# Attention and experts on 8 cores: score rows in two 64-row halves, masks in 64x128 tiles, one reordered program

**Profile.** How to read it: one execution, slowest core, us unless ns; L and a number is a source line. 1 busy time by engine, 2 the same in 40 slices (tenths; PEclk the granted TensorE clock), 3 DMA queues, 4 the chain that set the end, 5 groups by cost and what they waited for, 6 DMA issues and landing times.

```text
span 106.3 us, 2366 instructions; the slowest of 8 cores (103.3 to 106.3 us)
## 1 busy us (share of the span) xinstructions
PE 85.9 (81%) x943; PEld 58.0 (55%) x943; DVE 67.0 (63%) x181; ACT 42.6 (40%) x95; POOL 25.6 (24%) x25
## 2 busy tenths in 40 slices
PE   2992000999990099999999999999999999999980
PEld 2992000749970055585565464675655656685770
DVE  1379999327957032508668859779499788604732
ACT  5046000229741002222424456527355373759710
POOL 6999996000000002221442500000000000000130
PEclk9999955559997555559999999999999999999998
DMA  2869889400034444454300000000000000000001
GB/s 68 184 107 157 138 278 400 177 9 3 0 39 104 96 101 91 92 103 96 99 25 0 3 0 6 0 0 6 0 0 6 0 0 6 0 0 9 0 0 49
DMA packets 4682, 6.52 MB, mean 61 GB/s; under 512 B 704, under 2 KB 2880, under 8 KB 4672
## 3 DMA queue, kind: packets, MB, share of 16 engines
q1 hardware_dynamic: 4672, 6.38, 25.6%
HBM read 4.28 MB, written 0.13 MB: 42 GB/s over the span
## 4 chain that ended last, share of the span: by engine, by line
PE 64%; DVE 19%; DMA 8%; SPq 3%; ACT 2%; issue 1%; DVEq 0%
PE ps L821 12%; PE ps L782 11%; DVE xn L532 10%; PE ps L850 9%; PE ps L867 9%; PE ps L794 8%; DMA rows<-terms 5%; PE ps L824 5%; PE ps L755 3%; DMA x_sb<-x 3%; SPq L361 3%; DVE rows L708 2%; PE ps L750 2%; PE ps L857 2%; DVE bn L514 2%; DVE terms L556 1%
## 5 line engine op out<-in xcount | busy, mean ns | idle before, releaser
L672 DVE TENSOR_REDUCE mx<-ps 128x1 f32<-128x512 f32 (+3 forms) x48 | 25.8, 551 | 18.4 <-PE ps L824 13.2
L477 ACT ACTIVATE probs<-ps 128x384 f32<-128x384 f32 (+4 forms) x44 | 22.2, 520 | 16.6 <-PE ps L857 15.4
L821 PE MATMUL ps<-rows 80*32 80x512 bf16 (+3 forms) x192 | 17.3, 350 | 5.4 <-DMA rows<-terms 5.2
L782 PE MATMUL ps<-own_t,w_gu 128*128 128x256 f32 x64 | 19.4, 442 | 0.0
L405 POOL TENSOR_TENSOR hid<-gate,up_sb 128x256 f32<-128x256 f32 x10 | 7.2, 725 | 35.9 <-ACT up_sb L466 35.9
L464 ACT ACTIVATE gate<-ps 128x256 f32<-128x256 f32 x16 | 6.0, 384 | 23.3 <-PE ps L782 23.3
L850 PE MATMUL ps<-rows 80*128 80x256 bf16 (+7 forms) x128 | 14.9, 227 | 0.1
L782 PEld LDWEIGHTS ps<-own_t,w_gu 128*128 128x128 f32 x64 | 12.8, 217 | 2.3 <-issue 0.9
L398 POOL MEMSET rows<- 32x16384 bf16 x1 | 13.7, 13741 | 0.0
L821 PEld LDWEIGHTS ps<-rows 80*32 80x32 bf16 x192 | 5.0, 94 | 12.9 <-DMA rows<-terms 5.7
L867 PE MATMUL ps<-probs,v_all 128*9 128x256 f32 (+7 forms) x256 | 12.0, 287 | 0.0
(11 more groups left out here) (101 smaller groups left out, 84.9 us busy)
## 6 DMA issues: line engine op xcount, KB each, us to landing
w_gu<-w_gate_up SPq DMA_DIRECT2D x4, 512.0 KB, 9.3
rows<-terms SPq DMA_DIRECT2D x16, 120.0 KB
w_d<-w_down SPq DMA_DIRECT2D x4, 256.0 KB, 10.4
x_sb<-x SPq DMA_DIRECT2D x2, 256.0 KB, 3.5
w_in_sb<-w_in SPq DMA_DIRECT2D x1, 192.0 KB, 4.3
x_own_sb<-x_own SPq DMA_DIRECT2D x1, 128.0 KB, 3.2
out<-o_sb SPq DMA_DIRECT2D x2, 64.0 KB, 1.5
masks_sb<-masks SPq DMA_DIRECT2D x1, 80.0 KB, 4.0
```

The source lines that it names most:

```text
L477: nc.scalar.activation(probs[:, n % PROBS, 0:UNIT_COLS[u]], ps[:, B_BANKS[n % len(B_BANKS)], 0:UNIT_COLS[u]], ACT.Exp, scale=SCALE)\
L672: nc.vector.tensor_reduce(mx[:, g % 2, half, kb:kb + 1], ps[:, a_bank(what), 0:keys], X, ALU.max)\
L782: last = nc.tensor.matmul(ps[:, GU_BANKS[s], i * TOK:(i + 1) * TOK], w_gu[:, e, i, c * P:(c + 1) * P], own_t[:, :], start=True, stop=True)
L821: last = nc.tensor.matmul(ps[h * OWN:(h + 1) * OWN, bank, 0:keys], q_all[0:ROWS, head, own], k_all[0:ROWS, head, k0:k0 + keys], start=True ...
```

**Starting point.**

- time, median of 3: 108.27 us (107.56 to 108.28)
- span of the profiled execution, slowest core: 106.3 us (the cores: 103.3 to 106.3)
- busy PE / DVE / ACT / POOL: 85.9 / 67.0 / 42.6 / 25.6 us
- mean granted TensorE clock, die 0 / die 1: 0.904 / 0.892
- chain that ended last, by engine: PE 64%, DVE 19%, DMA 8%, SP's queue 3%, ACT 2%
- chain, costliest lines: L821 maxima products 12%, L782 `up` 11%, DVE L532 `xn` 10%, L850 `score_b` 9%, L867 `weigh` 9%, L794 `down` 8%

**Task.**

```python
xn = layernorm(x)                                   # x: (2, 1024, 128) f32
q, k, v = split(xn @ in_proj_w.T + in_proj_b)       # 16 heads of 8
scores = q @ k.T * 8 ** -0.5, future keys masked    # causal
s = (softmax(scores) @ v) @ out_proj_w.T + out_proj_b
probs = softmax(xn @ Wr); top 2 of 8 experts, weights normalised -> combine
f = sum_e combine[:, e] * ((relu(xn @ Wg[e]) * (xn @ Wu[e])) @ Wd[e])   # DFF 256
out = x + s * silu(f)
```

**Modification.** The program is written anew around the same mathematics.

- Two heads share a "pair" of `rows`: head parity 0 has SBUF rows 0 to 63, parity 1 rows 64 to 127 (48 score rows, 3 rows of maxima, the rest fill). The maxima products are 64 rows x 64 queries, four of them (2 row halves, 2 column halves) for up to 512 keys; `B` products are 64 rows x 128 keys.
- A maxima unit holds 64 queries (two token blocks) of four heads in two banks; there are 6 units a group (12 pieces before). Its mask is added by two products, one for each half of the rows, from a 64x128 identity and 64x256 mask rows. DVE reduces two banks in one instruction.
- The maxima are placed by four small DMAs a group from `m_turned`, where a DVE multiplication placed them before.
- Ones in `rows`: GpSimd fills 32 rows x 4096 f32 words, ScalarE 16 rows x 4096 words, DVE 16 rows x 1024 words with zeros. Before GpSimd filled 32x2048 f32 and 32x16384 bf16.
- x is loaded and normalised in two halves, 1/sqrt is exp(-0.5 ln); query and key terms are spread for two pairs at a time, the first half of the keys first.
- Expert weights multiply the tokens before `up` (`S`: products spread `combine` over partitions, DVE multiplies), so that all `down` products accumulate in one bank; the output is computed transposed. All relu and `up` copies are on ScalarE in 512 columns, all 8 multiplications on GpSimd in 512 columns.
- Exponentials take two banks in one instruction, 5 a group (11 before).
- The order is given by three hand-written lists; all expert work comes ahead of the first `B`.

```diff
-            nc.gpsimd.memset(q_all[0:BESIDE, :, :].bitcast(F32), 0.0)
-            nc.gpsimd.memset(k_all[0:BESIDE, :, :], 1.0).then_inc(rows_ready, 1)
+            nc.gpsimd.memset(rows[96:P, :, TOK:].bitcast(F32), ONES_PAIR).then_inc(ones_ready, 1)
...
-                    sp.dma_start(rows[BESIDE:ROWS, h, :], terms[dims, :, :]).then_inc(qk_loaded[g], 16)
+            def spread(pair, cols, done):
+                sp.dma_start(rows[FIRST:FIRST + SPREAD, pair, cols], terms[16 * pair:16 * pair + 16, :, cols])\
+                  .then_inc(done, 16)
...
+            for pair in range(2):
+                spread(pair, slice(0, TOK + CH), rows_half[0])
...
+A_UNITS = ((0, 0, 256, 0), (1, 0, 512, 0), (2, 0, 512, 0), (3, 0, 512, 0), (2, 512, 256, 1), (3, 512, 512, 1))
+B_UNITS = ((0,), (1,), (2, 7), (3, 6), (4, 5))
+PE_ORDER = """
+    T0 K0 V0 T1 L Q K1 V1 G0 G1 G2 G3 A0.0 G4 A0.1 A0.2 G5 A0.3 C G6 A0.4 S0 G7 A0.5 S1 U0
+    A1.0 S2 U1 A1.1 M0 S3 U2 A1.2 D0 A1.3 U3 A1.4 D1 U4 A1.5 D2 A2.0 U5 M1 A2.1 D3 U6 A2.2 D4 A2.3
+    U7 A2.4 D5 A2.5 D6 D7
+    B0.0 B0.1 M2 A3.0 P0.0 B0.2 A3.1 P0.1 B0.3 A3.2 P0.2 B0.4 A3.3 P0.3 B1.0 A3.4 P0.4 B1.1 A3.5 P1.0 B1.2
+    P1.1 M3 B1.3 P1.2 B1.4 P1.3 B2.0 P1.4 B2.1 P2.0 B2.2 R1 P2.1 B2.3 P2.2 B2.4 P2.3 B3.0 P2.4 B3.1 P3.0
+    B3.2 R2 P3.1 B3.3 P3.2 B3.4 P3.3 P3.4 R3""".split()
...
-                for h in range(G):
-                    head = g * G + h
-                    last = nc.tensor.matmul(ps[h * OWN:(h + 1) * OWN, bank, 0:keys], q_all[0:ROWS, head, own],
-                                            k_all[0:ROWS, head, k0:k0 + keys], start=True, stop=not with_mask)
-                if with_mask:
-                    last = nc.tensor.matmul(ps[:, bank, keys - P:keys], ident_h[:, :], masks_h[:, 0:P],
-                                            start=False, stop=True)
+                    for h in range(2):
+                        for r in range(2):
+                            side = slice(*A_ROWS[r])
+                            last = nc.tensor.matmul(
+                                ps[64 * h:64 * (h + 1), BANKS[what][r], 0:keys],
+                                rows[side, 2 * g + h, 64 * pb:64 * (pb + 1)],
+                                rows[side, 2 * g + h, TOK + k0:TOK + k0 + keys], start=True, stop=not masked)
+                    if masked:
+                        for r in range(2):
+                            side = slice(64 * r, 64 * (r + 1))
+                            last = nc.tensor.matmul(ps[:, BANKS[what][r], keys - 2 * P:keys], ident64[side, :],
+                                                    hidden[side, :], start=False, stop=True)
...
-                    nc.vector.tensor_reduce(mx[:, g % 2, half, kb:kb + 1], ps[:, a_bank(what), 0:keys], X, ALU.max)\
-                      .then_inc(a_used, 1)
+                        nc.vector.tensor_reduce(mx[:, g % 2, piece, :, pb], ps[:, bank:bank + 2, 0:keys], X, ALU.max,
+                                                negate=True).then_inc(a_used, 1)
...
+                        sp.dma_start(rows[M_ROW[r]:M_ROW[r] + MP, 2 * g + h, 0:TOK].rearrange("p (b v) -> p b v", b=4),
+                                     m_turned[4 * MP * r:4 * MP * (r + 1), g % 2, 64 * h:64 * (h + 1)])\
+                          .then_inc(maxima_placed[g], 16)
...
+                                nc.tensor.matmul(ps[:, bank + r, start:start + width(kb)],
+                                                 rows[side, 2 * g + h, TOK + kb * P:TOK + (kb + 1) * P],
+                                                 rows[side, 2 * g + h, kb * OWN:TOK],
+                                                 start=(h == 0 and n == 0), stop=False)
...
+                    nc.scalar.activation(probs[:, n % PROBS, :, 0:cols], ps[:, bank:bank + 2, 0:cols], ACT.Exp,
+                                         scale=SCALE).then_inc(exp_done, 1)
```

More of the change, by code:

```diff
@@ L52 @@
 MASKED = -1e30
[L55 to L77, removed]
+MASK_WORDS = (2 * P + P + EXPERTS) // 2
@@ L102 @@
[L102 to L135, removed]
@@ L138, in spaced @@
[L138 to L154, removed]
@@ L155, with unit_cols @@
[L155 to L165, removed]
+def unit_cols(u):
+    return 2 * sum(width(kb) for kb in B_UNITS[u])
@@ new lines, in numbers, with count, banks_of @@
+def numbers(what):
+    return tuple(int(n) for n in what[1:].split(".") if n)
+def count(order, kinds, what):
+    return sum(w[0] in kinds for w in order[:order.index(what) + 1])
+def banks_of():
+    banks = {"T0": (0,), "T1": (1,), "K0": (2,), "K1": (3,), "V0": (0,), "V1": (1,), "L": (6,), "Q": (7,)}
+    early, small = 0, 0
+    for what in PE_ORDER:
+        kind, at = what[0], numbers(what) if what[1:] else ()
+        if kind in "GSUC" or what in ("M0", "M1"):
+            banks[what] = ((4, 5, 6)[early % 3],)
+            early += 1
+        elif kind == "A":
+            n = at[0] * NA + at[1]
+            banks[what] = ((0, 1), (2, 3))[n % 2] if at[0] < GROUPS - 1 else ((0, 1), (2, 0), (1, 2))[at[1] % 3]
+        elif kind in "MR":
+            banks[what] = ((0, 1)[small % 2],)
+            small += 1
+        elif kind == "D":
+            banks[what] = (7,)
+        elif kind == "B":
+            banks[what] = ((4, 5), (6, 7))[(at[0] * NB + at[1]) % 2]
+        elif kind == "P":
+            banks[what] = (2,) if at[0] == 2 else (3,)
+    return banks
@@ L235, in build @@
-        o_sb = sb("o_sb", [P, TILES, E])
-        x_loaded = [sem(f"x_loaded{i}") for i in range(2)]
[L239 to L242, removed]
-        end_loaded = sem("end_loaded")
-        ffn_loaded = [sem(f"ffn_loaded{i}") for i in range(EXPERTS // 2)]
+        c_rest = sb("c_rest", [P, TILES, EXPERTS])
+        c_parts = sb("c_parts", [P, TILES, MP, EXPERTS], BF16)
@@ new lines, in build @@
+        o_sb = sb("o_sb", [P, TOK])
+        x_loaded = [sem(f"x_loaded{i}") for i in range(2)]
+        keys_loaded = sem("keys_loaded")
+        values_loaded = sem("values_loaded")
+        gates_loaded = [sem(f"gates_loaded{i}") for i in range(4)]
+        ups_loaded = [sem(f"ups_loaded{i}") for i in range(4)]
+        downs_loaded = [sem(f"downs_loaded{i}") for i in range(2)]
+        end_loaded = sem("end_loaded")
+        rows_half = [sem(f"rows_half{c}") for c in range(2)]
+        rows_loaded = [None] + [sem(f"rows_loaded{g}") for g in range(1, GROUPS)]
@@ L246, in build @@
+        maxima_placed = [sem(f"maxima_placed{g}") for g in range(GROUPS)]
+        stored = sem("stored")
+        warm_ready = sem("warm_ready")
+        var_ready = sem("var_ready")
+        root_ready = sem("root_ready")
+        act_step = sem("act_step")
+        pool_step = sem("pool_step")
         ident_ready = sem("ident_ready")
[L247 to L250, removed]
+        ones_ready = sem("ones_ready")
@@ L252, in build @@
+        low_ones_ready = sem("low_ones_ready")
+        copied = sem("copied")
+        hid_ready = sem("hid_ready")
         dve_step = sem("dve_step")
[L253 to L256, removed]
+        xn_ready = sem("xn_ready")
         xn_turned = sem("xn_turned")
-        xnt_ready = [sem(f"xnt_ready{i}") for i in range(2)]
+        xnt_ready = sem("xnt_ready")
@@ L274, in build @@
+        rest_done = sem("rest_done")
+        mid_done = sem("mid_done")
+        low_done = sem("low_done")
         v_ready = sem("v_ready")
+        logits_cut = sem("logits_cut")
+        second_cut = sem("second_cut")
+        router_exp = sem("router_exp")
         route_step = sem("route_step")
[L276 to L279, removed]
+        combine_split = sem("combine_split")
@@ L281, in build @@
+        turned = sem("turned")
+        small_copied = sem("small_copied")
+        spread_done = sem("spread_done")
+        weighed_ready = sem("weighed_ready")
+        gate_done = sem("gate_done")
+        relu_done = sem("relu_done")
+        up_done = sem("up_done")
+        up_copied = sem("up_copied")
+        down_done = sem("down_done")
+        acc_copied = sem("acc_copied")
+        g_ready = sem("g_ready")
+        x_bg_ready = sem("x_bg_ready")
         a_scored = sem("a_scored")
@@ new lines, in a_reads, with read_of @@
+        def a_reads(what):
+            g, i = numbers(what)
+            if g < GROUPS - 1:
+                return sum(w[0] == "A" for w in DVE_ORDER[:DVE_ORDER.index(what) + 1])
+            return (GROUPS - 1) * NA + 2 * (i + 1)
+        def read_of(what):
+            kind = what[0]
+            if kind == "T":
+                return xnt_ready, int(what[1]) + 1
+            if kind == "K":
+                return terms_done(low_done, DVE_ORDER, "low" + what[1])
+            if kind == "V":
+                return v_ready, int(what[1]) + 1
+            if kind == "Q":
+                return terms_done(low_done, DVE_ORDER, "lowq")
+            if kind == "L":
+                return logits_cut, 1
+            if kind == "A":
+                return a_used, a_reads(what)
+            if kind in "CM":
```

(171 more changed lines are left out.)

962 lines of the change are left out of this document (461 added, 501 removed).

**Predicted.** After a start of 24 us, TensorE and DVE were to set the first stage (28 us, to 52) and ScalarE the second (22, to 74); with 6 for the end and 2 above the span, 82 us, range 76 to 90.

**Effect.** Change in run time: +5.0%.

The changed kernel takes 113.52 us (median of 6, 112.32 to 114.02), the kernel before 108.11 (median of 6). The ratio is 1.0495, 95% interval 1.0454 to 1.0535: about 5% slower. The profiled execution took 112.32 us, with a span of 110.5 us on its slowest core.

The account below looks back on a forecast made before the run.

Parts of the forecast that it names:

- The start: Before the first scores: shorter GpSimd fill saves about 10 us, spreading half the keys another 3; first scores at about 24 us.
- The stage of maxima and experts: From first scores to exponentials: DVE and TensorE about 24 us each, 28 with imperfect overlap, ending at 52 us.
- The stage of exponentials: Second stage, bound by ScalarE: about 4.7 us a group, four groups and slack 22 us, ending at 74 us.
- The end: After the exponentials: the end takes 6 us, and the measured times lie 2 us above the span.
- The rival: Score stages: row halves not side by side (19 us more), TensorE mostly at half clock: about 112 us; chance of slower 0.03.

**Why the prediction was wrong.**

Forecast were 82 us, measured 113.52. In the profiled execution the stages can be laid beside the forecast, on the slowest core.

- **The start: right.** Forecast was that a shorter GpSimd fill (10 us) and the spreading of half the keys (3 us) would bring the first scores from 37 to 24 us; they came at 24.0, with the turned tokens 9.0 us earlier and the way from them to the scores 4.0 shorter. With the kernel before given a split fill alone, it took 98.44 us instead of 107.92. The trace of the kernel before shows why: a fill of 13.7 us on GpSimd and a DVE operation that ended only after it. The Trainium skill, page "SBUF — State Buffer", section "SBUF: two separate sides", says that these two engines share a port pair by exclusive lock; the trace agrees, since five DVE operations took 10.75 us beside the long fill and 1.37 after the short one.
- **The stage of maxima and experts: the step that failed.** Forecast was 24 us of TensorE work at full clock, 28 with imperfect overlap. It took 49.0 us (24.0 to 73.0). Two errors. First the size: with idle products in TensorE's three pauses and three entries of the order lists moved (both described below), a core at a mean clock of 0.96 still needed 39.7 us, of which TensorE's own work was about 32 us, where 24 were forecast. At full clock (core 5, 54 to 69 us) a masked maxima unit took 0.55 us, of which the two mask products are 0.21; the forecast took columns only, about 0.32. The four records of an up or a down product mostly took 1.06 us together; in the kernel before they took 0.92 and 0.95, and 1.06 where they came straight after a maxima product. Second the clock: the forecast named the 0.53 of the kernel before and then priced the new stage at full clock. TensorE was at half clock (1.2 GHz) in nearly all the work from about 25 to 53 us; it had idled for the spread rows (2.2 of 3.4 us from 20.6), for the router's weights (2.0 us from 30.6) and for a weighing of the tokens (1.7 us from 45.7). Filling these pauses with products that nobody uses, and nothing else, brought 107.68 us, 5.8 less, with a clock of 1.00, 0.89 and 1.00 where it had been 0.60, 0.51 and 0.50.
- **The stage of exponentials: failed in size.** Forecast was 22 us, bound by ScalarE. It took 30.7 (73.0 to 103.7). ScalarE's rate was right (0.92 us for 896 columns in two banks, about 19 us in all), but it waited 10 us for TensorE. With a hand-written order, DVE did a 1.75 us reciprocal and three other SiLU operations ahead of a reduction that freed TensorE's banks. Moving it, one weighing of the tokens and one small copy, with no work changed, brought 107.62 us, 5.9 less. That took away a second stretch of half clock too: between 69 and 90 us the eight cores of the changed kernel had mean clocks of 0.66 to 0.92, and with the entries moved 1.00, or 0.81 on held cores. How much of the 5.9 us is the waits and how much the clock is not shown.
- **A step that the forecast did not have: a third clock level.** TensorE had been busy for 5.1 to 5.6 of the 6 us up to 20 us on all eight cores; then one pair of cores was granted 0.81 and had it to the end, but for stretches at 0.50. The mean clocks show such pairs in each of the 6 executions. With the pauses filled and the entries moved, such cores took 102 us and their neighbours 96 to 98: about 5 us, on the cores that set the time. With the gate products moved behind the first scores, so that TensorE paused from 17 to 24 us, no core of the profiled execution was held at 0.81, and the mean clocks of the other three (0.815 and more) show none; the time was 113.83 us all the same, as the work came later and fell to half clock for longer. The Trainium skill, page "TensorE: Matmul & The Clock Gate", Part 1, describes a peak-current limiter that takes a whole die to 13/16 of the clock (0.81) when three of its cores run dense products. The trace agrees on the level, and disagrees on the die: pairs went alone, cores 0 and 1 at 0.81 from 54 to 69 us with cores 2 and 3 at 1.00 and 0.95. Nor is a busy TensorE on all cores enough for it: the kernel before with the split fill had it busy for 49.7 of 50 us at 1.00 on each of the eight; whether those partly filled products are dense ones in the page's sense, no run shows.
- **The end: right.** It took 6.8 us and the time lay 1.8 above the span, where 6 and 2 were forecast.
- **The rival** of the forecast, 112 us, had row halves that don't run side by side and TensorE at half clock through most of it. That its time is near the measured one is in part luck: the half clock came, but the row halves did run side by side (four maxima products of 512 columns took 0.41 us, and 0.62 with all on one half of the rows).

The main cause of the outcome: the changed kernel wins 13 us up to the first scores and loses 17 us behind them, not in work, which is less on VectorE and ScalarE, but in how TensorE is fed and clocked. The pauses filled and the order entries moved give 9.1 us of it back (104.38 us, less than the kernel before), and the pairs at 0.81 are about 5. Since the early start by itself gives 98.44 us, the rest of the redesign costs about 15 us against that.

What stays open: what exactly brings the 0.81 on and holds it for the rest of a run (the pause was shown to prevent it, the rule behind it was not), and why TensorE stays at 0.50 while the records show it busy: 6.00 of 6 us in the changed kernel, and 33.00 of 33 with all scores from one half of the rows. So a busy share of 1 in the rows was no sign that the full clock would come back. The sum also leaves some 3 us of the 17 unassigned.

**What to carry to other kernels.**

Price a new stage at the clock that the profile shows for a stage fed like it, and look at each wait in a new list of orders as two costs, the wait and what the clock does after it. The entries moved here took away a wait and, with it, a stretch of half clock. In an order written by hand, ask of each operation that nobody waits for what stands behind it in its queue. Before a redesign, do its cheapest part alone: here one split fill gave 9 to 10%, and the whole redesign, which holds it, was 5% slower.

**What the runs showed that was not expected.**

- A granted clock of 0.81 that comes to pairs of cores, not dies, and lasts: by the mean clocks 6 of 6 executions of the changed kernel, 5 of 5 with three order entries moved, 5 of 6 with 30 instead of 100 idle products at the start, 7 of 8 with the pauses filled, 6 of 6 with pauses filled and entries moved; with a pause from 17 to 24 us 0 of 4. In the kernel before all eight cores show it once, from 32 to 33 us, and all are at 1.00 again by 48 us.
- Half clock with a fully busy engine for 33 us, and a second stretch of half clock between 69 and 90 us on all eight cores of the changed kernel, around the waits for the reduction and the turned maxima.
- A fill of 16384 bf16 words a partition on GpSimd took 13.7 us, the same bytes as f32 words about half (1.79 us for 2048, 5.21 for 6144).
